# The last score group's probability remainder moved from VectorE to GpSimd, with two reorderings beside it

**Trace summary.** How to read it: one execution, slowest core, us unless ns; L and a number is a source line. 1 busy time by engine, 2 the same in 40 slices (tenths; PEclk the granted TensorE clock), 3 DMA queues, 4 the chain that set the end, 5 groups by cost and what they waited for, 6 DMA issues and landing times.

```text
span 2257.8 us, 31362 instructions
## 1 busy us (share of the span) xinstructions
PE 1867.8 (83%) x8882; PEld 1520.2 (67%) x8882; DVE 1397.3 (62%) x2549; ACT 977.9 (43%) x1643; POOL 1003.6 (44%) x1124
## 2 busy tenths in 40 slices
PE   5646799898888989988898998899899677999860
PEld 5214577777777777777777777777778576887640
DVE  2424476777667677766767676677677567323446
ACT  0023456445545544554554455446455342333220
POOL 0101454356445734644573564457357431234434
PEclk9757899999989989999998999899999655999985
DMA  4476522222321322232132223213222642456877
GB/s 134 146 251 212 149 84 75 87 73 85 128 75 57 128 88 72 83 130 75 57 128 88 73 79 134 75 57 112 81 74 102 202 158 76 155 166 209 273 256 246
DMA packets 135353, 278.34 MB, mean 123 GB/s; under 512 B 20584, under 2 KB 43752, under 8 KB 134888
## 3 DMA queue, kind: packets, MB, share of 16 engines
q1 hardware_dynamic: 112912, 215.51, 28.2%
q0 software_dynamic: 22240, 60.44, 8.9%
HBM read 209.12 MB, written 66.79 MB: 122 GB/s over the span
## 4 chain that ended last, share of the span: by engine, by line
PE 49%; DVE 18%; issue 12%; ACT 9%; DMA 6%; SPq 3%; POOL 2%; DVEq 1%; ACTq 1%; POOLq 0%
PE ps L890 13%; PE ps L892 11%; PE ps L891 11%; ACT arena L711 4%; DVE small L1348 4%; PE ps L968 3%; ACT arena L746 3%; DVE arena L1354 2%; PE ps L1002 2%; DVE work L1382 2%; PE ps L1186 2%; DMA work<-pair_d,small 1%; DVE turning L1324 1%; ACT ps L754 1%; DMA work<-h_d,small 1%
## 5 line engine op out<-in xcount | busy, mean ns | idle before, releaser
L890 PE MATMUL ps<-arena 128*128 128x512 f32 (+1 forms) x1280 | 506.1, 395 | 127.2 <-ACT ps L754 81.1
L891 PE MATMUL ps<-arena 128*128 128x512 f32 (+1 forms) x1280 | 486.7, 380 | 0.0
L892 PE MATMUL ps<-arena 128*128 128x512 f32 (+1 forms) x1280 | 485.5, 379 | 0.0
L746 ACT ACTIVATE arena<-small 128x512 fp32r<-128x512 f32 x320 | 201.6, 630 | 564.5 <-DVE small L1348 564.5
L551 POOL TENSOR_TENSOR arena<-small,arena 128x512 fp32r<-128x512 f32 x192 | 250.3, 1304 | 434.6 <-ACT small L748 434.4
L890 PEld LDWEIGHTS ps<-arena 128*128 128x128 f32 x1280 | 249.6, 195 | 207.2 <-ACT ps L754 99.9
L1348 DVE SCALAR_TENSOR_TENSOR small<-ps,con 128x512 f32<-128x512 f32 x320 | 218.8, 684 | 113.7 <-PE ps L968 110.6
L892 PEld LDWEIGHTS ps<-arena 128*128 128x128 f32 x1280 | 249.1, 195 | 45.8
L891 PEld LDWEIGHTS ps<-arena 128*128 128x128 f32 x1280 | 250.9, 196 | 35.9
L711 ACT ACTIVATE arena<-ps 128x512 fp32r<-128x512 f32 (+1 forms) x304 | 174.5, 577 | 151.8 <-PE ps L892 111.6
L968 PE MATMUL ps<-arena 128*128 128x512 f32 (+1 forms) x768 | 214.6, 361 | 0.0
(11 more groups left out here) (235 smaller groups left out, 3521.5 us busy)
## 6 DMA issues: line engine op xcount, KB each, us to landing
arena<-head_o SPq DMA_DIRECT2D x64, 1024.0 KB, 4.8
hw<-head_w SPq DMA_DIRECT2D x64, 512.0 KB, 3.6
pair_d<-small SPq DMA_DIRECT2D x78, 256.0 KB, 2.3
work<-in_x SPq DMA_DIRECT2D x8, 1024.0 KB, 6.9
head_o<-arena SPq DMA_DIRECT2D x16, 512.0 KB, 3.0
work<-in_x POOLq DMA_DIRECT2D x8, 1024.0 KB, 6.3
table_d<-zeros SPq DMA_DIRECT2D x4, 2048.0 KB, 16.5
x_d<-work SPq DMA_DIRECT2D x8, 1024.0 KB, 4.6
```

The source lines that it names most:

```text
L746: act.activation(prob[:, g, 0, :], clipped[:, g, :], ACT.Exp, scale=SCALE).then_inc(s["e_hi"], 1)
L890: pe.matmul(o, wgt(0), act_(0), start=first, stop=False, skip_group_check=held)
L891: pe.matmul(o, wgt(1), act_(0), start=False, stop=False, skip_group_check=held)
L892: return pe.matmul(o, wgt(0), act_(1), start=False, stop=last, skip_group_check=held)
```

**Timings so far.**

- time, median of 3 runs: 2258.96 us (2258.85 to 2263.22)
- the profiled execution, its span: 2259.43 us, 2257.8 us
- TensorE (PE) busy: 1867.8 us, 83%
- VectorE (DVE) busy: 1397.3 us, 62%
- ScalarE (ACT) busy: 977.9 us, 43%
- GpSimd (POOL) busy: 1003.6 us, 44%
- chain that ended last: PE 49%, DVE 18%, issue 12%, ACT 9%

**Task.**

```python
scores = jnp.einsum('bhqd,bhkd->bhqk', q, k)
scores = jnp.clip(scores, -80.0, 80.0)
scores = jnp.where(causal[None, None], scores, -jnp.inf)
weights = jax.nn.softmax(scores / jnp.sqrt(jnp.float32(d_qk)), axis=-1)
attn = jnp.einsum('bhqk,bhkd->bhqd', weights, v)
out = attn.transpose(0, 2, 1, 3).reshape(B, S, H * D_H) @ W_O.T
...
x = x + ga * out
```

**Modification.** The remainder of group 4 is taken from VectorE and done by GpSimd in the next pair, directly before the last addition of sums; TensorE's last values step waits for it there, and the counts of the semaphores follow. ScalarE does the third rescaling of the pair before (`rescale` with t = 2) ahead of the exponentials of group 3 instead of behind them. VectorE does the first piece of its side work (`aside` with t = 0) behind the clip of group 2 instead of ahead of group 1's remainder and that clip.

```diff
--- before.py
+++ after.py
@@ -555,7 +555,7 @@
 
             def sum_front(pair):
 
-                need(pool, "e_lo_pool", 3 * pair + 1)
+                need(pool, "e_lo_pool", 4 * pair + 1)
                 done(pool, "e32", NG * pair + 1)
                 pool.tensor_tensor(halves(expo[:, 0, :], 1), halves(expo[:, 0, :], 1), expo[:, 1, 0:HALF].rearrange("p (h n) -> p h n", h=2),
                                    ALU.add).then_inc(s["esum"], 1)
@@ -620,6 +620,7 @@
                 for p in range(NPAIR):
                     pair = b * NPAIR + p
                     if p > 0 or not first:
+                        low_prob(pair - 1, 4)
                         sum_last(pair - 1)
                     if p == 0:
                         turn_rope(pair)
@@ -655,6 +656,7 @@
             with pool.Fori(1, B - 1) as b:
                 batch(b, False, False)
             batch(B - 1, False, True)
+            low_prob(B * NPAIR - 1, 4)
             sum_last(B * NPAIR - 1)
             scattered(ST - 1)
 
@@ -815,9 +817,9 @@
                     if follows:
                         high_query(pair + 1, 0, u)
                         high_rope(pair + 1, u)
-                    exps(pair, 3)
                     if p > 0:
                         rescale(pair - 1, u, 2)
+                    exps(pair, 3)
                     high_attn(pair, 0)
                     if p > 0:
                         rescale(pair - 1, u, 3)
@@ -976,19 +978,19 @@
 
                 if part == 0:
                     done(pe, "a_lo", 2 * (pair - 1))
-                    done(pe, "e_lo_pool", 3 * pair)
-                    done(pe, "e_lo", 2 * pair)
+                    done(pe, "e_lo_pool", 4 * pair)
+                    done(pe, "e_lo", pair)
                     weigh(0, 0, 0, 0, 0, HALF, True, False)
                     mm = weigh(0, 1, 1, 0, P, P, False, True)
                 if part == 1:
                     done(pe, "a_lo", 2 * (pair - 1) + 1)
-                    done(pe, "e_lo_pool", 3 * pair + 1)
+                    done(pe, "e_lo_pool", 4 * pair + 1)
                     mm = weigh(1, 0, 2, 0, 0, HALF, True, False)
                 if part == 2:
-                    done(pe, "e_lo_pool", 3 * pair + 2)
+                    done(pe, "e_lo_pool", 4 * pair + 2)
                     mm = weigh(1, 1, 3, 0, 0, HALF, False, False)
                 if part == 3:
-                    done(pe, "e_lo", 2 * pair + 1)
+                    done(pe, "e_lo_pool", 4 * pair + 3)
                     weigh(1, 2, 4, 0, 0, HALF, False, False)
                     mm = weigh(1, 3, 1, HALF, P, P, False, True)
                 mm.then_inc(s["v_mm"], 1)
@@ -1456,7 +1458,6 @@
                         add_out(back, 1, n, None)
 
                 if not first:
-                    low_prob(back, 4)
                     inverse_sums(back, 1, 0)
                 need(dve, "cq_hi", b + 1)
                 V.tensor_tensor(cq[:, 1, :], QP, cq[:, 0, :].bitcast(F32), ALU.subtract).then_inc(s["cq_lo"], 1)
@@ -1537,11 +1537,11 @@
                         add_out(back, 1 - u, 3, fresh)
                     if follows:
                         rotate(ahead, 1)
-                    aside(b, p, 0, first, last)
                     if tokens:
                         low_token(b + 1, 0)
                     low_prob(pair, 1)
                     clip(pair, u, 2)
+                    aside(b, p, 0, first, last)
                     if tokens:
                         low_token(b + 1, 1)
                     if p > 0:
```

**Effect.** Slower: a run takes 1.2% more time than it did.

The change made the kernel slower: 2287.02 us (median of 4 runs, 2283.0 to 2287.49) against 2259.32 us before (4 runs). The ratio is 1.0115, with a 95% interval of 1.0097 to 1.0132, some 28 us more.

What follows compares the result with a forecast made beforehand. TensorE, busy 83% of the span and in fixed order in attention, was taken to bound the kernel by its stops for other engines. 80 - 28 - 20 gave about 30 us slower, about 24 after absorption: 2283 us, range 2240 to 2310.

Steps and rivals of the forecast that it cites:

- The waits, read ahead of the change: TensorE's fourth values step waits for GpSimd's moved remainder: 5.1, 3.1, about 2 and 4.9 us short in fifth to eighth pair.
- The size of the loss: TensorE's new waits for the moved remainder: 15 us a batch, 11 to 12 after absorption, 80 us over seven batches.
- The side work of VectorE: VectorE's side work follows the third clip instead of delaying it: 4 us gained in a batch, 28 in all.
- The rescaling: ScalarE's rescaling ahead of the fourth pair of exponentials: 0.5 us gained in each of some 43 TensorE waits, 20 us.
- The remainder taken from VectorE: Removing the 0.7 us remainder frees VectorE time in which it mostly waits for TensorE: worth nothing.
- The rival, a slow engine: Experiments' second theory, no chance given: GpSimd is slow and in VectorE's way, wherever the remainder stands in its order.

**Why the prediction was right, and which terms were not.**

**The outcome and its main cause.** The forecast was 2283 us, the kernel took 2287.02. It is slower because the remainder of the last score group, moved to GpSimd, stands there behind the work that GpSimd does at the end of a pair (Newton steps, modulation, DMA issues), and TensorE's last values step waits for it. This is shown by moving it within GpSimd's order. With the remainder alone put ahead of that work the kernel took 2216.52 us; with the last addition of sums ahead of it as well, 2178.43 us, 109 us less than the change, with the same operations on the same engines.

**The waits, read ahead of the change.** The prediction took the time at which TensorE began the values step in the kernel before, and the time at which GpSimd's next remainder began, as the moment when the moved one would be ready. It read shortfalls of 5.1, 3.1, about 2 and 4.9 us in the fifth to eighth pair. In one batch after the change the waits were 5.22, 2.52, 1.65 and 4.37 us. This step held: apart from the moved operation, both engines keep their order, and only the semaphore between them is new.

**The size of the loss: too small.** The prediction let part of these waits be absorbed by others and counted 80 us. By its own words (half of the fifth pair's) 12.5 of 15 us would have been left in a batch, not the 11 to 12 that it used. With the two reorderings in place and only the move taken back, the kernel took 2185.86 us, so the move cost 101 us. TensorE's waits for it are 100.6 us, but the two are equal by chance. Between the profiled executions of these two kernels TensorE's idle time grew by 64 us only (341.6 to 405.2), since 38 us of other waits, for the last addition of sums and for VectorE's remainders, went away; so more was absorbed than predicted. Its busy time grew by 37 us (1843.0 to 1880.4), for the same number of matmuls at a mean granted clock of 0.882 in place of 0.901. The prediction had no term for that. Without the reorderings the move cost 118 us (2378.21 against 2259.86).

**The side work of VectorE: far too small.** The prediction gave 28 us, 4 in a batch, to doing it behind the third clip. By itself that took the kernel to 2180.67 us, 84 us below before, or 10.9 in a batch (mean of batches 1 to 6, as are the gains of the pairs below). The step that failed is the count of what the side work delayed. In one batch before, it held up group 1's remainder by 2.3, 0.6, 2.8, 3.3 and 0.5 us in the second to fifth and the seventh pair. The prediction named the second to fourth, and took part of that as hidden in VectorE's waits; these five pairs won 2.1, 3.8, 2.6, 1.6 and 1.5 us. Two things had no term. Group 1's remainder, delayed by the side work, came to lie under GpSimd's addition and took 1.39 us in place of 0.68 in the third pair. And the clip is ahead of exponentials, rescaling and projection, so the delay was also behind much of TensorE's 81.1 us of waits for ScalarE: these fell to 24.8 us with VectorE's order changed alone, about as much as TensorE's whole idle time fell (57 us). The rest was again busy time, 22 us less of it (1867.8 to 1845.3), with a granted clock of 0.902 in place of 0.894.

**The rescaling: too large.** ScalarE's reordering was put at 20 us. By itself it gave 4 us (2255.93 us; ratio 0.9974, interval 0.996 to 0.9989). The waits for the rescaling halved, from 81.1 to 39.3 us, and about 13 us of the difference turned up as waits for VectorE's additions to the output (8.5 to 21.4 us). Half a microsecond from each of 43 waits was no measure: with VectorE's side work still ahead of the clip, much of what one wait lost others took, and TensorE's whole idle time fell by 13 us, while its busy time rose by 9.5. Both reorderings together gave 74 us, no more than VectorE's alone.

**So the total was right by two errors.** Predicted were 80 us of loss and 48 of gain, cut to 24; measured were 101 and 74, a difference of 27. The loss was 21 us too small and the gain 26, and the sum did not show it: the cause was foreseen, the closeness of 2283 to 2287 is luck.

**The remainder taken from VectorE.** It was counted as worth nothing, since VectorE mostly waits there. With both GpSimd operations early the kernel took 0.9635 of the time before, with the remainder left on VectorE and the same reorderings 0.9662; the intervals (0.96 to 0.9671, 0.9632 to 0.9693) overlap, so these runs show no gain that can be told from nothing. They do not isolate it either, as the last addition of sums stood earlier in the first of the two only.

**The rival, a slow engine.** The Trainium skill, "GPSIMD Engine Reference", section 4.1, gives GpSimd about twice VectorE's time for elementwise operations with two inputs. The trace agrees: 1302 ns in the median for the remainder on GpSimd, 674 at the least on VectorE. But at a place where TensorE did not wait for it, no loss was left: with the remainder and the last addition of sums ahead of the end-of-pair work the kernel took 2178.43 us. That the longer operation costs nothing at all is not shown, since the remainder on VectorE was not run with that addition early.

**What to carry to other kernels.**

Before an operation is moved to a less busy engine, read what stands ahead of it in that engine's order at the moment when its result is needed: here GpSimd was busy 44% of the span before, and still came 5 us late. The shortfall can be read from the trace before, as the consumer's start against the end of the slot that the operation will have. Waits are not yet time: 100.6 us of them here were 64 us of idle time, and 37 us of busy time came on top. Optional work belongs behind the operation that another engine waits for, and a change with several parts is to be run in parts, as one line here hid 84 us behind a loss of 101.

**What the runs showed of the hardware that was not expected.**

VectorE's operations with two inputs from on-chip memory and GpSimd's slowed each other down. In the third pair of a batch group 1's remainder on VectorE took 1.39 us while GpSimd's addition ran, and 0.68 when it started 0.16 us ahead of that; GpSimd's addition then took 1.67 us instead of 1.28, so that the one which came second paid. The Trainium skill, "SBUF — State Buffer", section "Who interferes with whom", says that a VectorE instruction with two SBUF inputs contends with a GpSimd instruction that reads SBUF; the trace agrees.

A stall of TensorE cost more than itself. The windows of the kernel after, with the wait of 5.22 us in the first (columns: window, us, busy us and count of PE, PEld, DVE, ACT, POOL, then granted clock, DMA share, GB/s):

```profile
895.00:901.00 6.00, 1.41 (x3) 1.16 (x4) 0.10 (x1) 0.00 (x0) 4.30 (x11) 0.78 0.00 0
901.00:907.00 6.00, 6.00 (x21) 4.86 (x20) 3.43 (x6) 1.75 (x3) 1.74 (x2) 0.65 0.00 0
```

TensorE is busy in all of the second window, yet its granted clock is 0.65, between its two levels of 1.2 and 2.4 GHz: the engine, idle for 5.22 us before, spent part of that window at the lower one. Just behind the stall two matmuls with 512 columns started 0.43 us apart, where 0.23 us was usual; the last two lines are of the kernel before:

```profile
900.18 0.63 PE L893 MATMUL ps<-arena 128*128 128x512 f32 x1
900.61 0.63 PE L894 MATMUL ps<-arena 128*128 128x512 f32 x1
...
1026.90 0.39 PE L891 MATMUL ps<-arena 128*128 128x512 f32 x1
...
1027.13 0.39 PE L892 MATMUL ps<-arena 128*128 128x512 f32 x1
```

In the mean of batches 1 to 6 the granted clock of the fifth, sixth and eighth pair, those with the long waits, was 0.88, 0.93 and 0.89 after and 0.97, 0.99 and 1.00 before. Over the whole kernel the mean granted clock went from 0.894 to 0.882 and TensorE's busy time from 1867.8 to 1880.4 us; with both GpSimd operations early it was 0.904 and 1834.7 us.
